# Batch 0's stacks issued from two queues, modulation products between its qkv tiles, batch 1's qkv among the first row maxima

## What was changed

Batch 0's second stack is issued by ScalarE's queue, beside the first one on SyncE's. The products of `later_modulations` run one half after each qkv tile of batch 0, in place of warm-up matmuls, and are copied and finished right behind the turns of q and k. Batch 1's qkv, turns and stacks move to later steps, from -15 to -4 (with 16 added) to -12 to 2. One of batch 1's fills moves from behind qkv1 of batch 0 to behind batch 1's turn of h. "settle" stays at step -13.

```diff
 FRONT_FIRST = {"stats": -28, "norm": -28, "h_turn": -26, "qkv0": -24, "qk_turn0": -23, "qkv1": -22, "qk_turn1": -20,
-               "stack0": -20, "stack1": -19}
-FRONT_SECOND = {"stats": -39, "norm": -36, "h_turn": -35, "qkv0": -31, "qk_turn0": -28, "qkv1": -27, "qk_turn1": -26,
-                "stack0": -25, "stack1": -20}
+               "stack0": -20, "stack1": -20}
+FRONT_SECOND = {"stats": -39, "norm": -36, "h_turn": -35, "qkv0": -28, "qk_turn0": -25, "qkv1": -20, "qk_turn1": -18,
+                "stack0": -17, "stack1": -14}
...
-WARM_AT = {("qkv0", 0): 6, ("qk_turn0", 0): 4, ("qk_turn1", 0): 4, ("qkv0", 1): 8, ("qk_turn0", 1): 4,
+WARM_AT = {("qkv0", 0): 6, ("qkv0", 1): 8, ("qk_turn0", 1): 4,
            ("qk_turn1", 1): 7}
...
-SETTLE = FRONT_FIRST["stack1"] + 6
+SETTLE = -13
...
+        def stack(queue, b, c):
+
+            queue.wait_ge(S["t_free"], T_TURN["front", "qk_turn1", b] + 1)
...
+            for j, which, order in ((c, 0, Q_STACK), (2 + c, 1, K_STACK)):
+                for s, part in enumerate(order):
+                    queue.dma_start(unit(which, b, c)[STACK_AT[s]:P:SPREAD, :].bitcast(F32),
+                                    qk_p[part][:, j * T:(j + 1) * T].bitcast(F32)).then_inc(stack_sem[b % 2][c], 16)
...
                     if name == "stack0":
-                        stack(b, 0)
-                    if name == "stack1":
-                        stack(b, 1)
+                        stack(sp, b, 0)
+                    if name == "stack1" and b:
+                        stack(sp, b, 1)
...
                         nc.scalar.copy(h_p[0][:, :], hf).then_inc(S["h_hi"], 1)
                         if b == 1:
+                            fixed(1, 1, 0)
                             fixed(0, 1, 1)
                             fixed(1, 1, 1)
...
-                        if b == 0:
-                            fixed(t, 1, 0)
+                        if b == t == 0:
+                            fixed(0, 1, 0)
...
+                        if b == 0:
+                            act.wait_ge(S["mod_done"], t + 1)
+                            nc.scalar.copy(mod4[:, 2 * C * t:2 * C * (t + 1)], ST[t][0:B, :]).then_inc(S["mod_copied"], 1)
                         if key == ("front", "qk_turn1", 0):
-
-                            for j in range(2):
-                                act.wait_ge(S["mod_done"], j + 1)
-                                nc.scalar.copy(mod4[:, 2 * C * j:2 * C * (j + 1)], ST[j][0:B, :])\
-                                  .then_inc(S["mod_copied"], 1)
+                            stack(act, 0, 1)
...
-                    if (stage, name, b) == ("front", "stack1", 0):
-                        later_modulations()
+                        if key == ("front", "qk_turn1", 0):
+                            later_modulations()
...
                     three(BB[:, 0:C], lhs, lambda part, k: wqkv_p[part][:, k * 3 * C + 2 * C:(k + 1) * 3 * C], KC)\
                         .then_inc(S["b_full"], 1)
+                    if b == 0:
+                        later_modulations(t)
...
-                    if key == ("front", "qk_turn1", 0):
-                        later_modulations()
```

More of the change, by code:

```diff
@@ L380, in clear @@
                             padrow.unsqueeze(1).to_broadcast([P, tiles, ROW])).then_inc(S["xs_clear"], 16)
+        def stack(queue, b, c):
+            queue.wait_ge(S["t_free"], T_TURN["front", "qk_turn1", b] + 1)
+            if b < 2:
+                queue.wait_ge(fixed_sem[b], 4)
+            if b >= 2:
+                queue.wait_ge(S["st_full"], HEADS * (b - 2) + PAIRS * (c + 1))
+            for j, which, order in ((c, 0, Q_STACK), (2 + c, 1, K_STACK)):
+                for s, part in enumerate(order):
+                    queue.dma_start(unit(which, b, c)[STACK_AT[s]:P:SPREAD, :].bitcast(F32),
+                                    qk_p[part][:, j * T:(j + 1) * T].bitcast(F32)).then_inc(stack_sem[b % 2][c], 16)
         block = ctx.enter_context(nc.Block())
@@ L418, in load_part @@
                 sp.dma_start(dst, src).then_inc(S[f"ld_part{n % 2}"], 16)
[L420 to L431, removed]
             for step in STEPS_ALL:
@@ L1041, in _, with later_modulations @@
             last.then_inc(S["modt_full"], 1)
-            def later_modulations():
+            def later_modulations(j):
                 pe.wait_ge(S["ld_wmod_late"], 16)
[L1045 to L1049, removed]
+                for k in range(KC):
+                    last = M(ST[j][0:B, :], csilu[:, k, :], wstage[:, k, 2 * C * j:2 * C * (j + 1)],
+                             start=(k == 0), stop=(k == KC - 1))
+                last.then_inc(S["mod_done"], 1)
             def take(turn, free, key):
```

## The program it belongs to

```python
def reference(x, w_atten, w_proj, gate_w, w1, w2, w3, sw1, sw2, sw3, c, wmod):
    mod = (silu(c) @ wmod).reshape(4, 6, 1, -1)
    sa, ca, ga, sb, cb, gb = (mod[:, i] for i in range(6))
    ga, gb = (sign(g) * max(abs(g), 0.25) for g in (ga, gb))      # sign(0) is +1
    h = layernorm(x) * (1 + ca) + sa
    q, k, v = split(h @ w_atten.T)                                # 16 heads of 16
    att = softmax(causal(rope(q) @ rope(k).T / 4))
    x = x + ga * ((att @ v) @ w_proj.T)
    h = layernorm(x) * (1 + cb) + sb
    p = softmax(h @ gate_w.T)                                     # the best 2 of 8 keep their weights
    y = sum of p[e] * ((silu(h @ w1[e].T) * (h @ w3[e].T)) @ w2[e].T) over the best 2
    return x + gb * (y + (silu(h @ sw1.T) * (h @ sw3.T)) @ sw2.T)
```

## Baseline

| what | value |
|---|---|
| time, median of 3 runs | 290.25 us (289.5 to 290.41) |
| time of the profiled execution | 288.28 us, its span 286.5 us |
| busy: PE, DVE, ACT, POOL | 80%, 68%, 43%, 25% of the span |
| chain that ended last, by engine | PE 47%, DVE 22%, DMA 9%, issue 8%, SPq 5% |
| chain, SPq L430 (issue of the stacks) | 4% |
| granted TensorE clock, 34 to 44, 44 to 52, 52 to 64 us | 1.00, 0.52, 0.89 |
| stack copies, issue to landing (page) | 3.0 to 3.2 us |

### Profiler output for the unedited kernel

How to read it: one execution, slowest core, us unless ns; L and a number is a source line. 1 busy time by engine, 2 the same in 40 slices (tenths; PEclk the granted TensorE clock), 3 DMA queues, 4 the chain that set the end, 5 groups by cost and what they waited for, 6 DMA issues and landing times.

```text
span 286.5 us, 5529 instructions
## 1 busy us (share of the span) xinstructions
PE 227.9 (80%) x1709; PEld 187.4 (65%) x1709; DVE 195.7 (68%) x566; ACT 123.5 (43%) x288; POOL 71.8 (25%) x90
## 2 busy tenths in 40 slices
PE   6988686959977997599869476987988999999600
PEld 2552454838855885477637255877978999999500
DVE  6674857674868797867644548868769777775356
ACT  4344622433554454346335434364543556555200
POOL 6021110011110110051002400453412454444472
PEclk9999995697999999899979957895999999999955
DMA  6999723873594015422302311251352243421093
GB/s 192 362 336 336 199 69 111 257 219 113 158 244 152 0 30 155 148 77 63 121 2 72 102 61 53 69 143 34 107 161 78 78 126 114 121 71 34 12 317 113
DMA packets 29973, 37.33 MB, mean 130 GB/s; under 512 B 4067, under 2 KB 24804, under 8 KB 29946
## 3 DMA queue, kind: packets, MB, share of 16 engines
q1 hardware_dynamic: 24234, 28.89, 34.5%
q0 software_dynamic: 1872, 4.23, 4.2%
q10 hardware_dynamic: 3840, 3.86, 4.1%
HBM read 16.60 MB, written 14.86 MB: 110 GB/s over the span
## 4 chain that ended last, share of the span: by engine, by line
PE 47%; DVE 22%; DMA 9%; issue 8%; SPq 5%; POOL 4%; ACT 4%; POOLq 0%; ACTq 0%; DVEq 0%
PE ST L1060 9%; PE A L1060 5%; SPq L430 4%; PE Y L1060 4%; PE Y L1113 3%; DVE rowmax L864 3%; PE TB L1060 3%; PE SQ L1099 3%; PE BB L1060 2%; POOL xs L511 2%; PE SQ L1238 2%; PE ST L1080 2%; PE SQ L1095 2%; DMA rows<-ys 2%; PE ST L1029 2%
## 5 line engine op out<-in xcount | busy, mean ns | idle before, releaser
L864 DVE TENSOR_REDUCE rowmax<-SQ 128x2 f32<-128x256 f32 (+1 forms) x64 | 34.5, 551 | 13.6 <-PE SQ L1099 13.4
L595 ACT ACTIVATE PR<-ST 128x384 f32<-128x384 f32 x64 | 31.0, 491 | 28.3 <-PE ST L1080 27.7
L1099 PE MATMUL SQ<-arena_lo,arena_hi 126*128 126x256 f32 (+1 forms) x128 | 30.9, 331 | 0.0
L548 POOL DMA_INDIRECT ys<-V,target x23 | 22.4, 973 | 26.6 <-DVE target L1012 22.7
L1080 PE MATMUL ST<-arena_hi,arena_lo 128*128 128x256 f32 (+1 forms) x128 | 28.1, 302 | 0.0
L511 POOL DMA_INDIRECT xs<-rows,slot x16 | 16.6, 1037 | 42.7 <-DVE slot L831 39.1
L1095 PE MATMUL SQ<-mask_b,ident_b 128*128 128x256 bf16 x64 | 19.5, 304 | 7.0 <-DVE rowmax L864 3.9
L674 ACT ACTIVATE ra<-ST 128x176 f32<-128x176 f32 x39 | 12.4, 318 | 27.3 <-PE ST L1060 27.3
L523 POOL TENSOR_TENSOR ra<-ra,rb 128x256 f32<-128x256 f32 x8 | 7.8, 970 | 60.6 <-DVE rb L909 60.6
L1099 PEld LDWEIGHTS SQ<-arena_lo,arena_hi 126*128 126x128 f32 x128 | 22.3, 218 | 0.1
L1080 PEld LDWEIGHTS ST<-arena_hi,arena_lo 128*128 128x128 f32 x128 | 20.4, 200 | 1.0
(11 more groups left out here) (239 smaller groups left out, 668.1 us busy)
## 6 DMA issues: line engine op xcount, KB each, us to landing
wstage<-in_w SPq DMA_DIRECT2D x14, 352.0 KB
xs<-gb_bc SPq DMA_DIRECT2D x9, 520.0 KB, 9.2
xs<-gb_bc ACTq DMA_DIRECT2D x7, 520.0 KB, 4.2
PR<-xs SPq DMA_DIRECT2D x19, 130.0 KB, 2.1
arena_hi<-qk_hi SPq DMA_DIRECT2D x16, 128.0 KB, 3.2
arena_lo<-qk_hi SPq DMA_DIRECT2D x16, 128.0 KB, 3.0
spread<-mods SPq DMA_DIRECT2D x4, 384.0 KB, 3.7
wstage<-in_wmod SPq DMA_DIRECT2D x1, 1024.0 KB, 7.1
```

The lines of the kernel that those rows point to most:

```text
L548: G.indirect_dma_start(out=ys[:, :], out_offset=bass.IndirectOffsetOnAxis(ap=target[:, j % XR:j % XR + 1], axis=0), in_=yrow[:, j % YR, :] ...
L595: nc.scalar.activation(PR[:, n % PSLOTS, :], ST[n % 2][:, 0:3 * P], ACT.Exp, scale=D ** -0.5)\
L864: VE.tensor_reduce(rowmax[:, t, col:col + 2], src, AX.X, ALU.max).then_inc(S["sq_free"], 1)
L1099: last = M(bk[:, e, 0:(t + 1) * P], unit(0, b, c)[0:Q_ROWS, at + t * P:at + (t + 1) * P], unit(1, b, c)[0:Q_ROWS, at:at + (t + 1) * P], st ...
```

## Measured

New time over old: 1.0297, so slower.

The changed kernel takes 298.74 us (median of 4 runs, 297.9 to 298.91) where the kernel before took 289.99 us beside it (289.5 to 290.41): ratio 1.0297, 95% interval 1.027 to 1.0323, or 8.7 us slower. The profiled execution took 298.62 us, its span 296.8 us. The two profiled executions lie 10.3 us apart and the medians 8.7, since the one of the kernel before (288.28 us) was quicker than its other runs.

The account below looks back on a forecast made before the run. The prediction took a chain of hand-overs, not throughput, to bound the kernel where the change acts. It summed -1.5 + 0.5 + 1.5, plus about 1 for the clock, to +1.5 us: 291.7 us, range 287.0 to 296.0.

Parts of the forecast that it names:

- The net of the forecast: Whole kernel: -1.5 + 0.5 + 1.5 and about 1 for the clock, given as +1.5 us; chance of slower 0.50.
- The cast of w_proj frees VectorE at 36.9 us instead of 38.4: VectorE behind the w_proj cast: earlier load issue, with three fills before the cast, releases it 1.5 us sooner.
- The first maxima gain little: Batch 0's first row maxima: little gain, since twelve stack copies share the DMA engines with the clears; no size given.
- The half maxima are ready 2 us earlier: Batch 0's row maxima: halves ready some 2 us earlier, yet scores of keys start about 52.0 us, 0.5 us later.
- A wait of 3 us for batch 1's first stack: Before batch 1's first row maximum: stack lands about 59 us; statistics and normalisation use half, 1 to 2 us remain.
- About 1 us for the clock: TensorE idle from about 25.6 to 33 us may lose its clock, partly paid back later: about 1 us lost.
- The other side: Half clock of 44 to 52 us vanishes, batch 1's copies land sooner: 287.3 us; chance of faster 0.32.

## Looking back

### Why the prediction was wrong

The prediction was 291.7 us, range 287.0 to 296.0; the measured 298.74 us lies outside. The side was right, the size about a sixth of the measured one (1.5 for 8.7 us).

**The main cause.** The products that make batch 1's q, k and v (qkv) come in two token tiles, and batch 1's "stack" is the set of DMA copies that lays its q and k out for the row maxima. Before the change, the first tile ran at 30.15 us, while TensorE waited for the copies of batch 0's stack, and the second at 36.54 us, while VectorE waited for the cast of w_proj. The change put the first tile between batch 0's second and third row maximum, onto the path, and left the wait empty: 10.73 us without a matmul before the first row maximum. Worse, batch 1's first stack is issued from 58.17 us instead of 44.19 us, and batch 1's first row maximum waits 5.46 us for it. The new steps of batch 1 alone, in the kernel before, made it 1.0202 times as long (5.6 us by the medians), of 1.0297 for the whole change; the whole change with the old steps of batch 1 put back took 1.0049 times the kernel before. With only batch 1's second tile and stacks late it was 1.0139 times (3.6 us). The traces agree on the late stack: from the scores of keys to batch 2's first qkv it took 17.3 to 18.0 us in the five kernels with the late stack, and 12.9 to 14.2 us in the three without, so it costs some 4.4 to 5.1 us against the kernel before. The late first tile shows between the first row maximum and the scores of keys: 20.4 to 22.2 us in the five kernels that have it, 17.6 to 18.1 us in the three others.

**The second cause.** Issuing batch 0's stacks from two queues delayed the stack that is needed first. With one queue the first row maximum started 7.5 to 9.0 us after the last VectorE instruction that makes q and k of batch 0 (four traces), with two 10.3 to 12.1 us (four traces). The whole change with both stacks back on one queue took 1.0208 times the kernel before, so the queues are worth about 0.9% (2.6 us), together with the place of w_proj's load, which moves with them. Under the old steps of batch 1 they weren't resolved: 1.0049, with 1 inside the interval. The Trainium skill, on the page "DMA: Bandwidth & Descriptors", section "Issuing engines are not separate DMA queues", says that DMAs from the scalar and the sync engine run on the same 16 DMA engines and interleave, and that starting them from several engines saves only the time to issue them. The traces agree: the issue of twelve copies ended at 28.7 us instead of 33.5 us, while the first stack, whose copies had been issued by 28.75 us before as well, was waited for until 35.93 us instead of 33.88.

Step by step:

- *The net of the forecast: -1.5 us for the earlier cast, +0.5 for the scores of keys, +1.5 for the wait, +1 for the clock.* It counts the gain of 1.5 us twice. The forecast's 52.0 us for the scores of keys (51.49 before) already had the earlier cast in it. Its own terms give +3.0 us, about 293.3 us, which is still 5.5 us short.
- *The cast of w_proj frees VectorE at 36.9 us instead of 38.4, 1.5 us gained.* VectorE's next instruction came at 37.74 us instead of 38.39. The load, issued at 28.77 us, took 7.7 us to land among the twelve copies; and the reduce of the late first row maximum (36.69 us), which stands ahead of the cast's second half in VectorE's order, would have held it up to the same time. The 0.65 us gained were worth nothing: the second reduce came at 37.81 us, and VectorE then idled 3.73 us for batch 1's products.
- *The first maxima gain little, since twelve copies share the DMA engines.* The sharing was seen rightly, but it was put at nothing. The first stack landed later than before, the first maximum came 2.05 us later (35.93 for 33.88), and the queues were worth about 2.6 us by the run without them.
- *The half maxima are ready 2 us earlier and the scores of keys start at 52.0 us.* The turn of the first half's maxima came 2.45 us later (49.63 for 47.18), and the scores of keys at 56.99 us. Besides the late first maximum, the sum had left out what the first tile does to TensorE: eight warm-ups (3.20 us, mostly at the lower clock) and the qkv (2.2 us) stand in order between the second and the third row maximum, 37.14 to 42.47 us. From the first row maximum to the scores of keys it took 21.1 us instead of 17.6, and 20.4 us with one queue.
- *A wait of 3 us for batch 1's first stack, of which 1 to 2 remain, as VectorE's statistics and normalisation fill it.* This is the step that failed most. The wait was 5.46 us, and from the scores of keys to batch 2's first qkv it took 17.95 us instead of 12.88: all 5.1 us remain. Only the statistics ran in the wait (at 60.75 us). The normalisation stands behind the row maximum in VectorE's order and moved from 58.39 to 67.07 us with it. Batch 1's last turn ended at 58.1 us, not 52.8, and the stack took 7.8 us from first issue to use (58.17 to 65.97 us), not 6.2: two of its six issues took 2.07 us together instead of 1.24, while ScalarE's queue had two clears of 520 KB on the way.
- *About 1 us for the clock, lost in the empty stretch.* The clock did fall: it was granted 0.51 from 26 to 38.5 us, and the eight warm-ups behind the stretch took 3.20 us where eight took 1.90 at full clock before. What that costs in the end no run shows. With 40 warm-ups in the stretch the clock held at 1.00 within it, but TensorE idled for its last 2.46 us and the clock was 0.50 behind it; the eight warm-ups took 2.85 us and the kernel 1.0302 times the kernel before, against 1.0297 without them.
- *The other side: the half clock of 44 to 52 us goes away.* It moved rather than went. From 40.2 to 50.1 us the granted clock was 1.00, but from 50.1 to 53.4 us it was 0.50, and there batch 1's second tile ran, from 50.18 to 53.85 us, 3.7 us where it took 2.4 us before.

Left open: what of these parts is the lower clock's, and what the late first tile costs by itself. By time it is the difference of 1.0202 and 1.0139, whose intervals overlap, and it was not run alone. Moving only the second tile earlier in the changed kernel took the wait before batch 1's first maximum from 5.46 to 0.87 us and gave no time back (1.0313). In its trace batch 2's qkv did come 3.7 us sooner, counted from the last VectorE instruction on batch 0's q and k, but against the change's the trace lost 2.6 us ahead of that instruction and 2.7 us behind batch 2's qkv. Why none of its four runs came below 297.42 us isn't known.

### What to carry to other kernels

Work that lies in a wait for a DMA can be free; before moving it, ask what will fill the wait and what the moved work now stands in front of on each in-order engine. A producer that is moved later must be followed to its first consumer, through issue, landing and whatever stands behind that consumer: with only batch 1's second tile and stacks late, the next milestone (the scores of keys) showed nothing, and the one behind it came 3.5 us later. And a gain that is already in a milestone's time isn't subtracted from it again. Two queues shorten the issue, not the transfer: issue the copies that are needed first by themselves, and the rest behind them.

### What was not expected of the hardware

With two queues issuing six copies of 128 KB each, the first copies took 5.3 to 5.8 us to land and the last of each queue 7.8 to 7.9 us, behind the tail of the clears (520 KB each, 9.7 us from issue to landing by the profile's page). In the same stretch the kernel before, with one queue, took 3.3 to 4.7 us for such copies (medians of both stacks; the last copy of the first stack alone 5.7 us). The DMA view of the changed kernel from 24 to 45 us (KB each, median us from issue to landing):

```profile
arena_hi<-qk_lo ACTq DMA_DIRECT2D x1, 128.0 KB, 5.3
arena_hi<-qk_lo SPq DMA_DIRECT2D x1, 128.0 KB, 5.8
arena_lo<-qk_lo ACTq DMA_DIRECT2D x1, 128.0 KB, 7.9
arena_lo<-qk_lo SPq DMA_DIRECT2D x1, 128.0 KB, 7.8
```

The same of the kernel before, 24 to 34 us:

```profile
arena_lo<-qk_hi SPq DMA_DIRECT2D x4, 128.0 KB, 3.3
...
arena_lo<-qk_lo SPq DMA_DIRECT2D x2, 128.0 KB, 4.7
```

The delay at the front passed to the end nearly one for one: from batch 2's first qkv to the end of the span it took 221.2 to 222.3 us in six of the traces, 219.9 us with the warm-ups in the hole and 224.6 us with the second tile early, while what had been lost before it differed by up to 11 us.
